# Patches of the third block in their own buffer, two norms ahead of the power tables, finer waits in the out-projection

### What does this kernel compute?

```python
h = patchify(x) @ W.T + b                        # 768 -> 256
xn = layer_norm(layer_norm(h)) * gamma + beta
Q, K, V = (xn @ Wm.T + bm for m in "QKV")        # 16 heads of 64
gate = silu(xn @ Wg.T + bg)
state = alpha * state + k v^T;  o = q . state    # a decaying scan over the 49 tokens
h = h + layer_norm(h) + (o * gate) @ WO.T + bO
z = layer_norm(h)
scores = sigmoid(z @ gate_w.T)                   # 32 experts, 4 of 8 groups, top 8, weights times 2.5
h = h + sum(weight_e * expert_e(z)) + shared(z)  # gate, up and down of 128 hidden channels
```

### What was edited?

Block 2's raw patches get a buffer of their own, placed in the space of the odd weight buffer, and block 3 takes block 0's. Block 2's patches and the first weight chunk are loaded without a wait; `ORDER` is gone, and all blocks go through their chunks in the order 0 to 5. On VectorE the statistics and the normalizing of blocks 0 and 1, with the patch splits between them, now stand ahead of the powers and of all table copies. On ScalarE `root(1)` and `affine(0)` move ahead of the last two splits of block 3. GpSimd splits block 2's odd chunks before it waits for the first weight chunk. Three places in and around the out-projection wait for less: its first chunk stands ahead of the last `mix_values`, `turn_y` waits for each half of `y` by itself, and `route` waits for one of the two high copies of `x3` (the other is waited for in `turn_comb`).

```diff
-ORDER = (tuple(range(KP)), tuple(range(KP)), (1, 3, 5, 0, 2, 4), tuple(range(KP)))
...
-        patch_raw = [None, None]
+        patch_raw = [None, None, nc.alloc_sbuf_tensor_at("patch_third", [P, KP * BT], F32, offset=odd_base)[:, :]]
...
+        patch_raw.append(patch_raw[0])
...
-            return (2, 2, 0, 6)[b]
+            return (2, 6, 0, 6)[b]
+
+        PATCH_BANK = (0, 6, 0, 2)
...
-            for b in range(2, BLOCKS):
-                sp.wait_ge(s_patch_hi, KP * (b - 1))
-                sp.wait_ge(s_patch_lo, KP + (b - 2) * KP // 2)
-                if b == 3:
-                    sp.wait_ge(s_patch_lo_odd, KP // 2)
-                load_patches(b)
-                load_chunk(b - 2)
+            load_patches(2)
+            load_chunk(0)
+            sp.wait_ge(s_patch_hi, KP)
+            sp.wait_ge(s_patch_lo, KP)
+            load_patches(3)
+            load_chunk(1)
...
@@ block.tensor
-            patch_project(0, ORDER[0])
+            patch_project(0, range(KP))
+            patch_project(1, range(3))
             pe.wait_ge(s_consts_in, 16 * 4)
-            for b in range(BLOCKS - 1):
-                early = 4 if b >= 1 else 3
-                patch_project(b + 1, ORDER[b + 1][:early])
...
+            turn_h(0)
+            patch_project(1, range(3, KP))
+            patch_project(2, range(2))
+            turn_h(1)
+            turn_z(0)
+            patch_project(2, range(2, KP))
+            turn_z(1)
+            patch_project(3, range(2))
+            turn_h(2)
+            patch_project(3, range(2, KP))
...
-                if last:
-                    mix_values(STEPS * q + STEPS - 1)
...
-                pe.wait_ge(s_y_copied, 2 * (b + 1))
...
-                turn_tokens(y_ch, s_y_turned)
+                for m in range(KD):
+                    pe.wait_ge(s_y_copied, 2 * b + m + 1)
+                    for g in range(GROUPS):
+                        at = (g % 2) * D + m * P
+                        mm = pe.transpose(bank[2 + g // 2][0:GT, at:at + P],
+                                          y_ch[:, m * BT + g * GT:m * BT + (g + 1) * GT], ident[:, :])
+                mm.then_inc(s_y_turned, 1)
...
-                pe.wait_ge(s_x3_hi, 2 * (b + 1))
+                pe.wait_ge(s_x3_hi, 2 * b + 1)
...
-            out_project(0)
+            out_project(0, range(1))
+            mix_values(STEPS * CH // 2 - 1)
+            out_project(0, range(1, CH))
...
@@ block.vector, ahead of the powers
+            split_patches(2, (0,))
+            statistics(0)
+            split_patches(2, (2,))
+            normalize(0)
+            split_patches(2, (4,))
+            split_patches(3, (0,))
+            statistics(1)
+            split_patches(3, (2,))
+            normalize(1)
+            split_patches(3, (4,))
...
-            for b in range(KEPT):
-                if b == 1:
-                    fetch_biases(0, 0)
-                    split_patches(3, (0, 2))
-                statistics(b)
-                if b == 0:
-                    split_patches(2, (0,))
-                normalize(b)
-                split_patches(b + 2, ((2, 4), (4,))[b])
-                for j in ((0,), (1, 2))[b]:
-                    tables(j)
+            for j in range(SPANS):
+                tables(j)
+            fetch_biases(0, 0)
...
@@ block.scalar
             root(0)
             copy_h(1)
+            for k in range(4):
+                split_patch(3, k)
             residual(0)
-            for k in range(3):
+            root(1)
+            affine(0)
+            for k in range(4, KP):
                 split_patch(3, k)
-            affine(0)
-            for k in range(3, KP):
-                split_patch(3, k)
-            root(1)
             copy_h(2)
             residual(1)
             keep_h(2)
+            affine(1)
             copy_h(3)
-            affine(1)
...
@@ block.gpsimd
             split_patches(1)
+            split_patches(2)
             pool.wait_ge(s_chunk_in[0], 16)
-            split_high(*split_chunk(0, CHUNK_COLS), s_chunk_split)
-            split_patches(2)
-            split_rest(*split_chunk(0, CHUNK_COLS), s_chunk_split, 0)
+            split_weights(*split_chunk(0, CHUNK_COLS), s_chunk_split, 0)
             split_patches(3)
```

More of the change, by code:

```diff
@@ L71 @@
 POWERS = SEQ + HALF
-ORDER = (tuple(range(KP)), tuple(range(KP)), (1, 3, 5, 0, 2, 4), tuple(range(KP)))
-def patches_used(i):
-    return i // KP * KP + ORDER[i // KP].index(i % KP) + 1
 STEPS = 2 * BLOCKS
@@ L277, in build @@
         late_z_bias, late_scale, late_bias = late(160, LATE), late(168, LATE), late(176, LATE)
-        s_patch_in = [[sem(f"patch_in_{parity}_{i}") for i in range(len(PARTS))] for parity in ("even", "odd")]
+        s_patch_in = [[sem(f"patch_in_{b}_{i}") for i in range(len(PARTS))] for b in range(BLOCKS)]
         s_tokw_in = [sem(f"tokw_in_{i}") for i in range(len(PARTS))]
@@ L418, in load_patches @@
                     cols = slice(k0 * BT, k1 * BT)
-                    sp.dma_start(patch_raw[b % 2][:, cols], patches[:, b, cols]).then_inc(s_patch_in[b % 2][i], 16)
+                    sp.dma_start(patch_raw[b][:, cols], patches[:, b, cols]).then_inc(s_patch_in[b][i], 16)
             load_patches(0)
@@ L560, in patch_project @@
             def patch_project(b, chunks):
-                if b >= 2 and ORDER[b][0] in chunks:
-                    pe.wait_ge(s_h_copied, 2 * (b - 1))
+                if 0 in chunks:
+                    if b == 2:
+                        pe.wait_ge(s_h_copied, 2)
+                    elif b == 3:
+                        pe.wait_ge(s_res_done, 1)
                 for k in chunks:
@@ L576, in patch_project @@
                         cols = slice(k * D + m * P, k * D + (m + 1) * P)
-                        mm = three_pass(bank[6 * (b % 2) + m][:, 0:BT], [
+                        mm = three_pass(bank[PATCH_BANK[b] + m][:, 0:BT], [
                             (tok_hi[:, cols], tok_lo[:, cols], patch_at(0, b, k), patch_at(1, b, k),
-                             k == ORDER[b][0], k == ORDER[b][-1])])
+                             k == 0, k == KP - 1)])
                     mm.then_inc(s_patch_used, 1)
@@ L600, in turn_h @@
                 pe.wait_ge(s_h_copied, 2 * (b + 1))
-                if b == 1:
-                    pe.wait_ge(s_res_done, b)
+                if b == 3:
+                    pe.wait_ge(s_res_done, KEPT)
                 turn_tokens(h_ch, s_h_turned, first_bank=norm_bank(b))
@@ L727, in _ @@
             turn_h(BLOCKS - 1)
-            pe.wait_ge(s_res_done, KEPT)
             project(0, 0, 0, 0, first=True, mats=(2, 3))
@@ L828, in turn_comb @@
                 pe.wait_ge(s_comb_done, i + 1)
+                pe.wait_ge(s_x3_hi, 2 * BLOCKS)
                 for g in range(GROUPS):
@@ L1020, in split_patches @@
                     dve.wait_ge(s_patch_hi, KP * b + k + 1)
-                    dve.tensor_tensor(patch_at(1, b, k), patch_raw[b % 2][:, k * BT:(k + 1) * BT],
+                    dve.tensor_tensor(patch_at(1, b, k), patch_raw[b][:, k * BT:(k + 1) * BT],
                                       patch_at(0, b, k).bitcast(F32), ALU.subtract).then_inc(s_patch_lo, 1)
@@ L1028, in _ @@
             split_patches(1, range(0, KP, 2))
[L1031 to L1063, removed]
             tq = tab_q[:, :].rearrange("p (c t) -> p c t", c=CH)
@@ new lines, in _, with power, powers_done @@
+            statistics(0)
[7 more added lines that the diff above has]
+            split_patches(3, (4,))
+            dve.wait_ge(s_decay_e, 1)
+            n = [0]
+            def power(ins):
+                n[0] += 1
+                ins.then_inc(s_pw_step, 1)
+            def powers_done():
+                dve.wait_ge(s_pw_step, n[0])
@@ new lines, in _ @@
+            e_neg, alpha = decay[:, 0:CH], decay[:, CH:2 * CH]
+            power(dve.tensor_scalar(e_neg, e_neg, 1.0, None, ALU.add))
+            powers_done()
+            power(dve.reciprocal(alpha, e_neg))
+            powers_done()
+            power(dve.tensor_scalar(pw[:, :, HALF + 1], alpha, MIN_DECAY, None, ALU.max))
+            power(dve.tensor_scalar(rw[:, :, SEQ - 2], alpha, MIN_DECAY, None, ALU.max))
+            power(dve.memset(pw[:, :, HALF:HALF + 1], 1.0))
+            power(dve.memset(rw[:, :, SEQ - 1:SEQ], 1.0))
@@ new lines, in _ @@
+            k = 1
+            while k < SEQ - 1:
+                m = min(k, SEQ - 1 - k)
+                powers_done()
+                power(dve.tensor_tensor(pw[:, :, HALF + k + 1:HALF + k + 1 + m], pw[:, :, HALF + 1:HALF + 1 + m],
+                                        pw[:, :, HALF + k:HALF + k + 1].broadcast_to([P, CH, m]), ALU.mult))
+                e = SEQ - 1
+                power(dve.tensor_tensor(rw[:, :, e - k - m:e - k], rw[:, :, e - m:e],
+                                        rw[:, :, e - k:e - k + 1].broadcast_to([P, CH, m]), ALU.mult))
+                k *= 2
@@ L1179, in scale_keys @@
+            powers_done()
```

(18 more changed lines are left out.)

### Where does the old version spend its time?

How to read it: one execution, slowest core, us unless ns; L and a number is a source line. 1 busy time by engine, 2 the same in 40 slices (tenths; PEclk the granted TensorE clock), 3 DMA queues, 4 the chain that set the end, 5 groups by cost and what they waited for, 6 DMA issues and landing times.

```text
span 742.8 us, 17368 instructions
## 1 busy us (share of the span) xinstructions
PE 728.4 (98%) x5786; PEld 711.4 (96%) x5786; DVE 552.4 (74%) x1375; ACT 368.8 (50%) x783; POOL 371.6 (50%) x375
## 2 busy tenths in 40 slices
PE   8899999999999999999999999999999999999998
PEld 7789999999999998999999999999999999999997
DVE  7986778777777773389978677686867768677786
ACT  6676222122222224876656564655656465565643
POOL 5719999935737418767733334333333333333332
PEclk9999999999999999999999999999999999999999
DMA  7401665525133301001255443444434444354323
GB/s 277 177 1 59 208 220 193 185 108 192 62 113 122 136 2 43 1 2 38 76 189 182 162 145 104 148 171 163 131 110 166 164 164 119 116 178 164 123 67 108
DMA packets 43729, 94.49 MB, mean 127 GB/s; under 512 B 4640, under 2 KB 22176, under 8 KB 43680
## 3 DMA queue, kind: packets, MB, share of 16 engines
q1 hardware_dynamic: 43248, 93.06, 36.1%
q10 hardware_dynamic: 432, 0.79, 0.3%
HBM read 75.25 MB, written 18.58 MB: 126 GB/s over the span
## 4 chain that ended last, share of the span: by engine, by line
PE 92%; DVE 3%; DMA 2%; ACT 1%; issue 1%; POOL 0%; ACTq 0%; SPq 0%; DVEq 0%
PE bank L554 16%; PE bank L556 15%; PE bank L555 15%; PE bank L926 11%; PE bank L928 11%; PE bank L927 11%; PE bank L671 4%; PE bank L701 3%; PE bank L676 3%; PE bank L658 2%; DMA weights_raw<-in_w_qkvg 1%; PE bank L595 1%; DMA gated_heads<-in_w_tok 1%; PE bank L587 1%; DVE work L1354 1%
## 5 line engine op out<-in xcount | busy, mean ns | idle before, releaser
L2007 POOL TENSOR_TENSOR gated_heads<-gated_heads,weights_tok_out 128x392 f32<-128x392 f32 x128 | 129.8, 1036 | 239.7 <-ACT gated_heads L1788 199.7
L1381 DVE TENSOR_TENSOR token_store<-bank,token_store 128x392 f32<-128x392 f32 x134 | 69.1, 557 | 83.7 <-PE bank L556 83.7
L1788 ACT ACTIVATE gated_heads<-bank 128x392 f32<-128x392 f32 x128 | 61.0, 511 | 102.6 <-PE bank L928 101.7
L554 PE MATMUL bank<-moving_parts,weights_tok_out 128*128 128x392 f32 x240 | 83.4, 348 | 3.1 <-POOL moving_parts L1856 1.7
L1595 ACT ACTIVATE work<-bank,small 128x392 f32<-128x392 f32 x32 | 18.9, 590 | 118.9 <-DVE gated_heads L1225 118.4
L554 PE MATMUL bank<-xn_hi,weights_even 128*128 128x392 f32 x160 | 57.8, 362 | 0.0
L555 PE MATMUL bank<-xn_hi,weights_even 128*128 128x392 f32 x160 | 54.5, 341 | 0.0
L556 PE MATMUL bank<-xn_lo,weights_even 128*128 128x392 f32 x160 | 54.3, 339 | 0.0
L1754 ACT ACTIVATE bank<-bank 128x392 f32<-128x392 f32 x64 | 29.7, 482 | 43.9 <-PE bank L928 43.5
L554 PEld LDWEIGHTS bank<-moving_parts,weights_tok_out 128*128 128x128 f32 x240 | 45.1, 188 | 4.8 <-issue 4.7
L556 PE MATMUL bank<-moving_parts,weights_even 128*128 128x392 f32 x144 | 49.2, 341 | 0.0
(11 more groups left out here) (241 smaller groups left out, 2353.5 us busy)
## 6 DMA issues: line engine op xcount, KB each, us to landing
weights_tok_out<-comb_dram SPq DMA_DIRECT2D x128, 196.0 KB, 3.5
weights_raw<-in_w_ffn SPq DMA_DIRECT2D x17, 768.0 KB, 6.1
weights_raw<-in_w_qkvg SPq DMA_DIRECT2D x8, 512.0 KB, 4.7
sum_in_even<-in_w_ffn SPq DMA_DIRECT2D x8, 512.0 KB, 4.5
weights_raw<-in_w_ffn SPq DMA_DIRECT2D x8, 512.0 KB, 4.4
operand_sums<-sum_in_even SPq DMA_DIRECT2D x8, 512.0 KB, 2.6
operand_sums<-sum_out_even SPq DMA_DIRECT2D x8, 512.0 KB, 2.6
operand_sums<-weights_raw SPq DMA_DIRECT2D x8, 512.0 KB, 4.1
```

What stands on the lines that cost most here:

```text
L554: pe.matmul(dst, wl, xh, start=first, stop=False)
L1381: ins = dve.tensor_tensor(acc(b, m), bank[first_bank + m][:, 0:BT], acc(b, m), ALU.add)
L1788: act.activation(silu_g[t][e], bank[e if t == 0 else 2 + e][:, 0:BT], ACT.Silu).then_inc(s_silu_done, 1)
L2007: pool.tensor_tensor(weighted[t][e], silu_g[t][e], comb[t][:, e * BT:(e + 1) * BT], ALU.mult).then_inc(s_weighted_done, 1)
```

### How fast was the old version?

| | |
|---|---|
| time, median of 3 runs | 745.69 us (744.2 to 747.12) |
| the profiled execution: its own time, its span | 745.05 us, 742.8 us |
| TensorE matmul busy | 728.4 us, 98% |
| VectorE, ScalarE, GpSimd busy | 552.4, 368.8, 371.6 us |
| share of TensorE in the chain that ended last | 92% |
| granted TensorE clock | 1.00 in every stretch from 0 to 90 us |
| TensorE busy in 0-10, 10-20, 20-30, 30-40, 40-50, 50-60 us | 7.36, 9.94, 8.23, 8.91, 10.00, 8.49 us |
| VectorE busy in the same stretches | 4.93, 9.63, 9.89, 9.18, 8.53, 6.41 us |
| VectorE's table copies (L1079 to L1085) | 27.10 to 28.13 us, and 37.04 to 39.59 us |
| first `scale_keys` on VectorE (L1185) | starts at 41.57 us |
| ScalarE's last patch split of block 2 (L1503) | ends at 20.56 us |

### What did the forecast say?

TensorE, busy for 98% of the span, was taken to bound the kernel, so only its idle stretches could be won: 2.3 us in the prologue plus 1.5 us around the out-projection, 3.8 us, giving 741.9 us, range 739.8 to 744.6.

### Faster or slower?

The edit hardly moved the run time (-0.37%).

| | before | after |
|---|---|---|
| time, median of 20 runs each | 746.81 us (744.01 to 748.45) | 743.57 us (743.32 to 744.37) |
| ratio, 95% interval | | 0.9963 (0.9955 to 0.9972) |
| the profiled execution: its own time, its span | 745.05, 742.8 us | 743.51, 741.7 us |
| TensorE matmul busy | 728.4 us | 728.9 us |
| last work on VectorE before the first keys | table copies end at 39.59 us | table copies end at 40.51 us |

The change is faster by 0.37% in the ratio. The two profiled executions differ by 1.5 us and not by the 3.2 us of the medians: the runs of the kernel before spread over 4.4 us, those of the changed one over 1.05 us, and the profile of before comes from the lower half. Eleven of the 20 runs of before took over 746.7 us; the other nine have a median of 745.04 us, 1.5 us above that of the changed kernel. The part on the prediction comes back to that.

A forecast was written before the change was run, and what follows sets the result against it.

The forecast's parts named there:

- the half per cent: Whole kernel: time within 0.5% of before, chance 0.44; faster by over 0.5% had 0.46, slower by over 0.5% had 0.10.
- The waits named in the prologue: Prologue: TensorE's waits for block 2's low part (1.7 us) and block 1's normed rows (1.1 us) go; 2.3 us counted.
- VectorE should be through them at about 39 us, just before the first keys come: Prologue: powers and tables, now behind the second norm, end near 39 us; first keys come near 39 instead of 41.57.
- The 1.7 us wait: Prologue: TensorE's wait for a low part of block 2's patches, with GpSimd awaiting the first weight chunk, goes whole.
- The out-projection's 1.5 us: Around the out-projection: of three waits (0.7, 0.7, 0.8 us) the first vanishes, the other two lose about 0.4 us each.
- The wait of `route`: Around the out-projection: a wait for the second of two ScalarE copies, expected to lose about 0.4 us.
- The early loads: Prologue: loads issued earlier may delay the first weights a little, so 2.3 of the 2.8 us are counted.
- The way to slower: Prologue: if the second norm stays at 36.51 us, work behind it ends near 45.5 us; time about 748.2 us.

### Why was the prediction right in its range and wrong in its split?

Forecast was 741.9 us, as 2.3 us won in the prologue and 1.5 us around the out-projection, with a range of 739.8 to 744.6 us. Measured were 743.57 us against 746.81 us: faster, by 0.37% in the ratio, within the range, and inside the half per cent that was given nearly the same chance as a larger gain.

The main cause of the outcome is the finer waits around the out-projection: of the 1.5 us between the two profiled executions 1.2 us lie there, and the prologue, which was to give the larger part, gave 0.3 us. The range was wide enough for that: with nothing won in the prologue the same sum gives 744.2 us (745.69 less 1.5), still inside it. That the medians differ by 3.2 us, close to the 3.8 us forecast, is luck: 11 of the 20 runs of before took over 746.7 us, and in a second comparison of the same two kernels the medians differed by 1.6 us (743.40 against 744.98 us).

- **The waits named in the prologue.** The forecast said that 2.8 us of TensorE's waiting would go. Of that 2.5 us went: the wait of 1.7 us for GpSimd's low part vanished and that of 1.1 us for the normed rows fell to 0.3 us. But waits of 0.9 and 0.8 us for VectorE's first scaled keys and queries took their place. Of the 2.3 us that were counted, 0.3 us were left at the first gated heads in the profiled runs.
- **The step that failed: "VectorE should be through them at about 39 us, just before the first keys come".** VectorE ended its table copies at 40.51 us, and it scaled the first keys at 41.87 us, 0.3 us later than before. The powers and tables were costed at 7.3 us, by rows of the kernel before; at their new place they took 10.7 us, because GpSimd made the low parts of the attention's input right beside them. The block of statistics that stands between the tables and the keys (40.55 to 41.87 us) was not counted. The stretched powers and tables are the main cause of the small gain in the prologue, and one run shows it: with GpSimd's second pair of those subtractions held until the tables are done, two copies fell from 1.06 to 0.22 us, the first keys came 1.7 us sooner, and the kernel took 741.62 us instead of 743.4 to 743.6. With both pairs held, powers and tables took 7.6 us, as they were costed, but TensorE then waited 1.2 us for the first pair and 1.3 us for ScalarE's work behind it, and the kernel took 743.61 us.
- **The 1.7 us wait.** It was treated as time on the path. With the third buffer and its early loads alone the wait went and the kernel took 745.23 us, ratio 1.0000 (0.9989 to 1.0011), with the first keys scaled at 41.55 us instead of 41.57. The likely reason, read from the trace and not tested by a run, is that GpSimd made its splits beside VectorE's powers, which took 6.67 us instead of 3.74.
- **The out-projection's 1.5 us.** It was nearly right: 1.2 us between the first gated heads and the first sum of the second norm, and 1.3 us by the times (with the prologue's part alone the kernel took 744.91 us, with the whole change 743.57). Put alone into the kernel before, the out-projection's part gave 0.9 us (744.47 against 745.36 us) with an interval that just holds no difference. The wait of `route` lost 0.2 us and not 0.4, and TensorE's last wait of that stage, for the last norm on VectorE, grew from 0.2 to 1.0 us.
- **The early loads** were charged half a microsecond for delaying the first weights. That did not come: ScalarE's first weight split starts at 4.03 us, before at 4.09, and GpSimd, which had waited 5.0 us for the first chunk of the attention's weights, no longer waits for it.
- **The way to slower.** It supposed that the second norm would not move while powers and tables fell behind it. The norm moved by 7.3 us (29.21 us instead of 36.51), so the time did not rise, but its other half, work behind the norm ending later than the keys could start, is what took the gain.

The rest of the difference between the medians lies in the runs of before, which spread over 4.4 us. With the early loads the runs spread less: over 1.05 us in the changed kernel, 0.8 us with the prologue's part alone and 1.7 us with the third buffer and its loads alone, and 3.7 us with the old loads and only the out-projection changed. One thing that varies is the landing of the first weights: in two profiles of the old prologue it differed by 0.77 us, and the first keys were scaled 0.67 us apart. The slowest runs show another. In the two later comparisons 11 of the 48 runs of the kernel before took over 746.7 us, each with a mean granted TensorE clock of 0.997 or 0.998, where the other 37 took 743.77 to 745.86 us at 0.999 or 1.000. By an estimate from these figures, 0.2% of 743 us is 1.5 us, a large part of the 2.4 to 2.6 us between the medians of the two groups. None of these runs was profiled, so where the clock fell, and whether late weights made it fall, is not shown. The slowest run with the third buffer alone (746.67 us) had 0.997 as well, so the early loads do not rule it out.

### What carries over to other kernels?

Before moving work on VectorE to another time, read what GpSimd does at the new time, and cost the work by rows that stood beside such GpSimd work, not by its rows at the old place: here 10.7 us and not 7.3. When TensorE's waits vanish, ask which engine is the next to set its pace: here VectorE was busy for 9.5 to 9.9 us of every 10 from 20 to 50 us, so only what shortened its own chain could count. And holding GpSimd back can be worth more than letting it run ahead (741.62 us with one pair of its subtractions held, 743.57 without), as long as the chains behind the held work are followed to their ends.

### What was not expected of the hardware?

In the changed kernel VectorE's powers and table copies, which read and write SBUF, were held up while GpSimd subtracted in SBUF: about one of them for the length of each subtraction. It is not always VectorE that waits: in the kernel before, a GpSimd subtraction of 128x512 at 26.09 us took 3.06 us beside VectorE's patch splits and copies of 0.22 us, where the one before it took 1.29. A copy of 128x128 took 1.06 us beside a GpSimd subtraction of about 1.0 us and 0.22 us with GpSimd idle; a multiplication of 128x8 with two SBUF inputs took 0.84 us and 0.18 us. Four statistics that read PSUM took no longer: 1.41 us at 24.36 us, beside GpSimd's subtractions for the weights (22.10 to 25.59 us), and 1.43 us at 17.77 us, where GpSimd was idle from 18.11 us to 19.53.

The Trainium skill, page "SBUF — State Buffer", section "SBUF: two separate sides", states that VectorE and GpSimd share a port pair which is "an exclusive lock, not a bandwidth split", held for the whole instruction. The trace agrees: GpSimd's pair of subtractions ends at 38.11 us and the second slow copy at 38.18, and the pair at 30.85 us ends at 32.90 us and the second slow multiplication at 32.93. The same page of the Trainium skill, section "Who interferes with whom", adds that a VectorE instruction with two SBUF inputs contends with a GpSimd instruction that reads SBUF, and one with at most one SBUF input outside the two-port modes doesn't; the multiplications (0.84 us) and the statistics from PSUM (1.41 us) agree. The copies have one SBUF input and were held up as well (1.06 us); in which mode they ran, no run here shows.
